# An adaLN attention block: product with Wo as three fp32r terms for 26 of 32 heads

### What does this kernel compute?

```python
mod = (silu(c) @ wmod).reshape(B, 6, 1, -1)       # B = 4, D = 512
sa, ca, ga, sb, cb, gb = ...                        # gates ga, gb are kept at least 0.25 in size
h = layernorm(x) * (1 + ca) + sa                    # x: 4 x 256 x 512, float32
q, k, v = h @ Wq + bq, h @ Wk + bk, h @ Wv + bv     # 512 x 4096: 32 heads of 128
q, k = rms_norm(q, gq), rms_norm(k, gk)             # over all 4096 columns
attn = softmax(q k^T / sqrt(128)) v                 # per head
x = x + ga * (attn @ Wo + bo)                       # Wo: 4096 x 512
h = layernorm(x) * (1 + cb) + sb
x = x + gb * (h @ W^T + bias + lora(h))             # 8 LoRA pairs of rank 16
```

### What does the change do?

For heads 0 to 25 (`TERMS`) the product with Wo is made of three fp32r products. ScalarE writes the output of the head rounded (`oT_hi`) and rounds Wo's rows of that head (`hi_wo`); VectorE makes the rests of both (`lo_o`, `lo_wo`). The two slots for Wo's halves are taken from the eight slots of the value weights, of which six are left from chunk 8 on. The normalisation of the probabilities goes from VectorE to ScalarE (`normalise`); VectorE keeps the reciprocal (`invert`). The sixteen weighings of the late modulations are laid on other steps, with two buffers for their weights instead of one, and the feed-forward weights load later. Heads 26 to 31 are as they were.

```diff
@@ -35,6 +35,9 @@
 BANKS = 4
 WV_SLOTS = 8
 WO_RAW = 4
+WO_SPLIT = 2
+V_SPLIT = WV_SLOTS - WO_SPLIT
+TERMS = 26
 PROBS = 3
 AHEAD = 3
 LEAD = 6
...
@@ -49,9 +52,10 @@
 PIECES = [slice(0, D // 2), slice(D // 2, 3 * D // 4), slice(3 * D // 4, D)]
 
 WHOLE_HI = 5
-MOD_STEP = [2, 8, 14, 20]
-GATE_STEP = MOD_STEP[0] + KT
-GATE_WORK = (12, 13, 18, 19, 24, 25)
+WEIGH_STEP = [2, 3, 4, 6, 7, 8, 10, 11, 12, 14, 15, 16, 18, 19, 20, 22]
+MOD2_STAGES = 2
+GATE_STEP = 7
+GATE_WORK = (23, 24, 25, 26, 27, 27)
 MOD2_WIDTH = D // (2 * KT)
 GATED_WO = H - 3
 STREAM_ORDER = [("k", 0), ("q", 0)] + [(j, p) for p in range(1, PAIRS - 1) for j in "qk"] + [("k", PAIRS - 1), ("q", PAIRS - 1)]
...
@@ -90,6 +94,8 @@
         early = sb("early", [P, 4 * D])
         work = sb("work", [P, 8 * S])
         oT = sb("oT", [P, 2, OWN])
+        oT_hi = sb("oT_hi", [P, 2, OWN], F32R)
+        oT_lo = sb("oT_lo", [P, 2, OWN], F32R)
         rk = sb("rk", [P, S])
         ident = sb("ident", [P, P])
         ones = sb("ones", [P, P])
...
@@ -122,8 +128,8 @@
         hi_chunk = w_hi[:, :].rearrange(chunk, s=WV_SLOTS)
         lo_chunk = w_lo[:, :].rearrange(chunk, s=WV_SLOTS)
         mod_w1 = wv_raw[:, :].rearrange("p (i k m) -> p i k m", i=KT, k=KT)
-        mod_w2 = w_raw[:, 0:KT * D].rearrange("p (k n) -> p k n", k=KT)
-        ffn = w_raw[:, KT * D:2 * KT * D].rearrange("p (k o) -> p k o", k=KT)
+        mod_w2 = [w_raw[:, i * KT * D:(i + 1) * KT * D].rearrange("p (k n) -> p k n", k=KT) for i in range(MOD2_STAGES)]
+        ffn = w_raw[:, 0:KT * D].rearrange("p (k o) -> p k o", k=KT)
         lora_a = w_raw[:, 2 * KT * D:(2 * KT + 1) * D].rearrange("p (k r) -> p k r", k=KT)
         lora_b = w_raw[:, (2 * KT + 1) * D:(2 * KT + 2) * D]
         xn = early[:, 0:2 * D].rearrange("p (t d) -> p t d", t=TT)
...
@@ -200,6 +206,12 @@
         def q_place(n):
             j = n % 2
             return q_bank[j if n < 2 else (n // 2 + 1) % BANKS][:, j * OWN:(j + 1) * OWN]
+
+        def v_slot(c):
+            return c if c < WV_SLOTS else (c - WV_SLOTS) % V_SPLIT
+
+        def wo_slot(n):
+            return V_SPLIT + n % WO_SPLIT
 
         def o_place(n):
             return (o_bank if n + 1 < H else o_last)[:, 0:OWN]
...
@@ -242,12 +254,13 @@
                 sp.dma_start(raw_chunk[:, c % WV_SLOTS], wv[c // KT, :, c % KT]).then_inc(wv_in[c % WV_SLOTS], 16)
 
             def load_wo(n):
-                after(sp, wo_mm, n - WO_RAW + 1)
+                held = n - WO_RAW
+                after(sp, wo_lo if held < TERMS else wo_mm, held + 1)
                 sp.dma_start(wo_raw[:, n % WO_RAW], wo[n * HD:(n + 1) * HD, :]).then_inc(wo_in[n % WO_RAW], 16)
 
             def load_mod2(m):
-                after(sp, mod2_weighed, KT * m)
-                sp.dma_start(mod_w2, wmod_late[m]).then_inc(mod2_in, 16)
+                after(sp, mod2_weighed, KT * (m - MOD2_STAGES + 1))
+                sp.dma_start(mod_w2[m % MOD2_STAGES], wmod_late[m]).then_inc(mod2_in[m % MOD2_STAGES], 16)
 
             for t in range(TT):
                 sp.dma_start(x_sb[:, t, :], x[t * P:(t + 1) * P, :]).then_inc(x_in[t], 16)
...
@@ -271,10 +284,13 @@
             for n in range(H):
                 if n + WV_SLOTS + LEAD < CHUNKS:
                     load_wv(n + WV_SLOTS + LEAD)
-                for m in range(1, 4):
-                    if n == MOD_STEP[m - 1] + KT - 1:
+                if n == 0:
+                    load_mod2(1)
+                for m in range(2, 4):
+                    if n == WEIGH_STEP[KT * (m - 1) - 1]:
                         load_mod2(m)
-                if n == HPG:
+                if n == WEIGH_STEP[3 * KT - 1]:
+                    sp.wait_ge(mod2_weighed, 3 * KT)
                     sp.dma_start(ffn, w_ffn).then_inc(ffn_in, 16)
                 if n == HPG + 1:
                     sp.dma_start(lora_a, lora_a_t).then_inc(lora_in, 16)
...
@@ -344,8 +360,8 @@
                 if c < WV_SLOTS:
                     act.wait_ge(k_mm, PAIRS - SPLIT + c // 2 + 1)
                 else:
-                    act.wait_ge(v_mm, c - WV_SLOTS + 1)
-                nc.scalar.activation(hi_chunk[:, c % WV_SLOTS], raw_chunk[:, c % WV_SLOTS], ACT.Copy).then_inc(wv_hi, 1)
+                    act.wait_ge(v_mm, c - (WV_SLOTS if c < WV_SLOTS + V_SPLIT else V_SPLIT) + 1)
+                nc.scalar.activation(hi_chunk[:, v_slot(c)], raw_chunk[:, c % WV_SLOTS], ACT.Copy).then_inc(wv_hi, 1)
 
             for k in range(KT):
                 affine(k)
...
@@ -400,20 +416,36 @@
             def copy_o(n):
                 act.wait_ge(pv_mm, n + 1)
                 after(act, wo_mm, n - 1)
-                nc.scalar.activation(oT[:, n % 2], o_place(n), ACT.Identity,
-                                     bias=vec[:, VEC_BV, n:n + 1]).then_inc(o_ready, 1)
+                into = (oT_hi if n < TERMS else oT)[:, n % 2]
+                nc.scalar.activation(into, o_place(n), ACT.Identity, bias=vec[:, VEC_BV, n:n + 1]).then_inc(o_ready, 1)
+
+            def hi_wo(n):
+                act.wait_ge(wo_in[n % WO_RAW], 16 * (n // WO_RAW + 1))
+                if n < WO_SPLIT:
+                    act.wait_ge(v_mm, V_SPLIT + n + 1)
+                else:
+                    act.wait_ge(wo_mm, n - WO_SPLIT + 1)
+                nc.scalar.activation(hi_chunk[:, wo_slot(n)], wo_raw[:, n % WO_RAW], ACT.Copy).then_inc(wo_hi, 1)
+
+            def normalise(n):
+                act.wait_ge(inv_done, n + 1)
+                nc.scalar.activation(prob[n % PROBS], prob[n % PROBS], ACT.Copy, scale=rowinv[:, n % 2:n % 2 + 1]).then_inc(prob_ready, 1)
 
             copy_v(0)
             act.wait_ge(rk_mm, 1)
             nc.scalar.activation(rk[:, :], rk_bank[:, 0:S], ACT.Copy).then_inc(rk_ready, 1)
             exp(0)
             exp(1)
+            normalise(0)
+            normalise(1)
+            exp(2)
             copy_pT(0)
-            exp(2)
             hi_wv(7)
             for n in range(H):
                 if n + 1 < H:
                     copy_pT(n + 1)
+                if n + AHEAD - 1 < H:
+                    normalise(n + AHEAD - 1)
                 if n == GATE_STEP + 1:
                     act.wait_ge(gate_mm, 1)
                     nc.scalar.activation(mod_acc[:, L_GA], gate_bank[:, :], ACT.Copy).then_inc(gate_copied, 1)
...
@@ -423,6 +455,8 @@
                     exp(n + AHEAD)
                 if (n + LEAD) % KT == KT - 1 and n + LEAD < CHUNKS:
                     copy_v((n + LEAD) // KT)
+                if n < TERMS:
+                    hi_wo(n)
                 copy_o(n)
 
             nc.scalar.activation(table[:, 3:4], ones[:, 0:1], ACT.Sqrt)
...
@@ -557,8 +591,8 @@
 
             def lo_wv(c):
                 dve.wait_ge(wv_hi, c + 1)
-                s = c % WV_SLOTS
-                nc.vector.tensor_tensor(lo_chunk[:, s], raw_chunk[:, s], hi_chunk[:, s].bitcast(F32), ALU.subtract).then_inc(wv_lo, 1)
+                s = v_slot(c)
+                nc.vector.tensor_tensor(lo_chunk[:, s], raw_chunk[:, c % WV_SLOTS], hi_chunk[:, s].bitcast(F32), ALU.subtract).then_inc(wv_lo, 1)
 
             bias_k(0)
             lo_head(2)
...
@@ -614,25 +648,25 @@
                 dve.wait_ge(max_done, n + 1)
                 nc.vector.tensor_tensor(negmax[:, i:i + 1], rowmax[:, i:i + 1], rms[:, 4, 1:2], ALU.mult).then_inc(negmax_done, 1)
 
-            def normalise(n):
+            def invert(n):
                 i = n % 2
                 dve.wait_ge(exp_done, n + 1)
+                after(dve, prob_ready, n - 1)
                 nc.vector.reciprocal(rowinv[:, i:i + 1], rowsum[:, i:i + 1]).then_inc(inv_done, 1)
-                dve.wait_ge(inv_done, n + 1)
-                nc.vector.tensor_scalar(prob[n % PROBS], prob[n % PROBS], rowinv[:, i:i + 1], None, ALU.mult).then_inc(prob_ready, 1)
 
             def copy_v(g):
                 dve.wait_ge(v_mm, KT * (g + 1))
                 nc.vector.tensor_copy(v[:, g, 1], v_bank[1][:, :]).then_inc(v_copied_dve, 1)
 
             def weigh_mod2(m, k):
+                weights = mod_w2[m % MOD2_STAGES]
                 if k == 0:
-                    dve.wait_ge(mod2_in, 16 * (m + 1))
-                    ins = nc.vector.tensor_scalar(mod_acc[:, m], mod_w2[:, 0], silu[:, 2, 0:1], 1.0 / P if m == L_CB else 0.0,
+                    dve.wait_ge(mod2_in[m % MOD2_STAGES], 16 * (m // MOD2_STAGES + 1))
+                    ins = nc.vector.tensor_scalar(mod_acc[:, m], weights[:, 0], silu[:, 2, 0:1], 1.0 / P if m == L_CB else 0.0,
                                                   ALU.mult, ALU.add)
                 else:
                     dve.wait_ge(mod2_weighed, KT * m + k)
-                    ins = nc.vector.scalar_tensor_tensor(out=mod_acc[:, m], in0=mod_w2[:, k], scalar=silu[:, 2, k:k + 1],
+                    ins = nc.vector.scalar_tensor_tensor(out=mod_acc[:, m], in0=weights[:, k], scalar=silu[:, 2, k:k + 1],
                                                          in1=mod_acc[:, m], op0=ALU.mult, op1=ALU.add)
```

(47 more changed lines are left out.)

### Where does the old version spend its time?

The page is one execution under the profiler, slowest core; times in us unless marked ns, Lnnn a source line. Parts: engine busy times, 40 slices in busy tenths (PEclk is TensorE's granted clock), DMA queues, the critical chain, the costliest instruction groups (busy, mean ns, idle before and its releaser), DMA issues.

```text
span 218.8 us, 3915 instructions; the slowest of 8 cores (215.0 to 218.8 us)
## 1 busy us (share of the span) xinstructions
PE 208.3 (95%) x1320; PEld 178.5 (82%) x1320; DVE 149.3 (68%) x392; ACT 111.4 (51%) x255; POOL 0.9 (0%) x8
## 2 busy tenths in 40 slices
PE   6779969999999999999999999999999999999995
PEld 6669969999999999998877777677777777775974
DVE  2856448787676869956576755686777677656585
ACT  5023353464354545446475656556657575465530
POOL 1000000000000000000000000000000000000000
PEclk9999999999999999999999999999999999999999
DMA  5999796897988797059614599986763942224001
GB/s 139 297 306 308 257 303 190 267 347 205 309 271 252 222 344 235 1 159 157 214 63 137 151 262 221 323 287 211 274 182 109 306 127 67 81 96 144 3 0 48
DMA packets 17155, 43.07 MB, mean 197 GB/s; under 512 B 2160, under 2 KB 2672, under 8 KB 16496
## 3 DMA queue, kind: packets, MB, share of 16 engines
q1 hardware_dynamic: 16992, 42.82, 65.2%
q10 hardware_dynamic: 144, 0.00, 0.0%
HBM read 42.55 MB, written 0.26 MB: 196 GB/s over the span
## 4 chain that ended last, share of the span: by engine, by line
PE 75%; DMA 13%; SPq 5%; DVE 3%; issue 2%; ACT 1%; ACTq 0%; DVEq 0%
PE bank L771 19%; PE bank L826 18%; PE bank L766 11%; PE bank L868 9%; DMA w_raw<-wk 8%; PE bank L860 6%; DMA w_raw<-wmod_late 5%; PE bank L842 5%; PE bank L850 3%; SPq L233 1%; PE bank L904 1%; PE bank L960 1%; PE bank L875 1%; SPq L217 1%; SPq L235 1%
## 5 line engine op out<-in xcount | busy, mean ns | idle before, releaser
L771 PE MATMUL bank<-hcat,w_hi 128*128 128x256 f32 x240 | 44.9, 287 | 1.8 <-DVE w_lo L509 1.8
L826 PE MATMUL bank<-w_hi,hcat 128*128 128x512 f32 x128 | 45.1, 433 | 0.5 <-ACT v L386 0.5
L771 PEld LDWEIGHTS bank<-hcat,w_hi 128*128 128x128 f32 x240 | 37.2, 191 | 2.0 <-DVE w_lo L509 2.0
L771 PE MATMUL bank<-hcat,w_lo 128*128 128x256 f32 x120 | 33.9, 283 | 0.0
L766 PE MATMUL bank<-h,w_raw 128*128 128x128 f32 x256 | 31.0, 275 | 0.0
L766 PEld LDWEIGHTS bank<-h,w_raw 128*128 128x128 f32 x256 | 30.0, 192 | 0.1
L868 PE MATMUL bank<-wo_raw,oT 128*128 128x512 f32 x58 | 29.7, 594 | 0.0
L826 PEld LDWEIGHTS bank<-w_hi,hcat 128*128 128x128 f32 x128 | 23.8, 189 | 5.3 <-DVE w_lo L561 0.9
L612 DVE CUSTOM_DVE_ANT_0 work<-bank,rk 128x256 f32<-128x256 f32 x32 | 13.6, 423 | 18.4 <-PE bank L842 17.0
L826 PE MATMUL bank<-w_lo,hcat 128*128 128x512 f32 x64 | 25.2, 394 | 0.0
L391 ACT ACTIVATE work<-work,negmax,rms 128x256 f32<-128x256 f32 x32 | 19.2, 600 | 10.7 <-DVE negmax L615 10.5
(11 more groups left out here) (137 smaller groups left out, 265.5 us busy)
## 6 DMA issues: line engine op xcount, KB each, us to landing
w_raw<-wq SPq DMA_DIRECT2D x16, 512.0 KB, 5.8
wv_raw<-wv SPq DMA_DIRECT2D x32, 256.0 KB, 6.0
wo_raw<-wo SPq DMA_DIRECT2D x32, 256.0 KB, 3.8
w_raw<-wk SPq DMA_DIRECT2D x14, 512.0 KB, 6.7
w_raw<-wmod_late SPq DMA_DIRECT2D x4, 1024.0 KB, 7.6
wv_raw<-wmod_early SPq DMA_DIRECT2D x3, 512.0 KB, 7.8
w_raw<-wk SPq DMA_DIRECT2D x4, 256.0 KB, 10.8
w_raw<-w_ffn SPq DMA_DIRECT2D x1, 1024.0 KB, 8.2
```

Source lines behind the costliest of these rows:

```text
L771: last = mm(k_place(n), lhs[:, s, n % 2, k, :], hcat[:, k, rhs], start=k == 0 and i == 0, stop=k == KT - 1 and i == 2)
L826: last = mm(v_bank[t][:, :], hcat[:, k, lhs], rhs[:, s], start=k == 0 and i == 0, stop=k == KT - 1 and i == 2)
```

### How fast was the old version?

| | before |
|---|---|
| time, median of 2 runs | 219.47 us (219.22 to 219.72) |
| profiled execution, its own time | 220.58 us |
| span of its slowest core | 218.8 us (all cores: 215.0 to 218.8) |
| TensorE (PE) busy | 208.3 us, 95% |
| VectorE (DVE) busy | 149.3 us, 68% |
| ScalarE (ACT) busy | 111.4 us, 51% |
| DMA | 43.07 MB, mean 197 GB/s |
| granted TensorE clock | full on all cores |

### What happened to the run time?

Change in run time: -1.5%.

The changed kernel takes 215.84 us (median of 11 runs, 214.52 to 217.33), the kernel before 219.18 us in runs beside it. The ratio is 0.9853, with a 95% interval of 0.9822 to 0.9884: 3.3 us or 1.5% faster. The cores' spans went from 215.0 to 218.8 us down to 211.6 to 213.9 us. Medians are of all executions; of the kernel before, four of 23 (222.66 to 249.72 us) and of the kernel with the moves alone one of ten (248.38 us) ran in a slower state of the chip and enter no ratio.

The account below looks back on a forecast made before the run. The prediction took TensorE to set the pace in the head loop, at a new 3.17 us a head. Its terms summed as 219.5 - 4.4 - 0.4 + 0.3 = 215.0 us, range 213.6 to 218.2.

Parts of the forecast that it names:

- The main cause: TensorE in the head loop: three fp32r products (0.69 us) replace one fp32 product (0.86 us), saving 0.17 us a head, 4.4 us.
- The path to slower: ScalarE and VectorE in the head loop: dependent work does not overlap, 3.6 us a head, 225.9 us; slower by over 2%: 0.08.
- the new loop between ScalarE and VectorE: Head loop, output copy through rounding: 3.03 us a head, or 3.5 in every fourth head, with the value copy.
- the margin: Head loop: TensorE needs the low output only over 2 us later, so the late fourth heads are absorbed.
- stumbles: Where the modulations load and where the value projection ends: 0.3 us added.
- The 0.4 us for the modulations: Weighings spread and loaded earlier may return TensorE's 0.49 us idle between 140 and 150 us; 0.4 us subtracted in the sum.

Follow-up runs that it names:

- the kernel with the moves alone: Changed kernel with the product with Wo left as one fp32 product for every head, normalisation move, respread weighings and six value slots kept: 218.41 us, 0.9972 of before.

### Why was the prediction right, and where a term was mis-sized?

**The main cause, right.** The kernel got faster because TensorE, which outside a few steps is never idle in the head loop, does the product with Wo in three fp32r products, 0.23 us apart, instead of one fp32 product of 0.86 us. The head takes 3.187 us instead of 3.345. With the moved normalisation, the respread weighings and the changed buffers but with the product with Wo left in fp32 for every head, the kernel took 218.41 us, 0.9972 of before (0.9939 to 1.0005), and the head 3.345 us. Between that kernel and the changed one lie 2.6 of the 3.3 us, and the head loop went from 97.3 to 94.1 us on all cores: that is the products' part. The other 0.8 us are not clear of zero.

The Trainium skill's page "FP8 and Floating Point Precision" (TensorE Precision Notes) says that true fp32 takes four passes through the array. The trace agrees: 0.86 us is 3.7 times the 0.23 us of one fp32r product, or 4 passes of 0.215 us. By that count three products would spare one pass in four, 0.215 us by estimate; measured was less, 0.158 us a head, because the fp32r products stand 0.23 us apart.

**The path to slower, rightly held unlikely.** The danger was the new loop between ScalarE and VectorE: output copy, its low half, Wo's low half, maxima, exponential, rounding of Wo. The prediction put it at 3.03 us, 3.5 with the value copy, from start to start of records; the full records would have made it 3.6 on average and the kernel 6 us slower. It measured 3.03 and 3.50. The Trainium skill's page "ScalarE: Activation LUTs" (What ACT_TABLE_LOAD costs) has ScalarE's neighbouring instructions overlap by about 93 ns; the trace agrees: the next record starts 0.53 us after a rounding record of 0.61 us, an overlap of 0.08 us.

**What the prediction made too little of: the margin.** It held that every fourth head, where the loop of ScalarE and VectorE takes 3.5 us because the value copy comes in, would be absorbed, as TensorE needs the low half of the output only over 2 us later. In the steady stretch these heads are absorbed, but the 2 us were not there: in the profiled execution the low half was done only 0.45 to 1.8 us before TensorE's next product with the values (heads 0 to 24). And that loop's average is 3.14 us against TensorE's 3.187; the prediction's own figures, 3.03 three times and 3.5 once, make 3.15 against its 3.17. With one of the three products left out, TensorE had 6.0 us less to do, and the head loop got only 1.1 us shorter. The change stopped 0.04 us a head short of where it would have turned from one bound into another.

**The mis-sized term: stumbles.** The sum was 219.5 - 4.4 - 0.4 + 0.3 = 215.0 us; measured were 215.84, 3.3 us less than before instead of 4.5. The prediction gave a gain of over 2% the larger chance, 0.49, and one within 2% 0.43; it was 1.5%. The saving was 0.158 us a head, not 0.17: 4.1 us instead of 4.4. The stumbles, put at 0.3 us, are 0.9 us by the trace: 0.3 in step 2 and 0.6 in steps 26 and 27 (step n runs from the transposes of head n+1 to those of head n+2). Step 2 is not where the modulations load, as the prediction had it: a new group of values waits there for ScalarE's value copy, and with the normalisation back on VectorE, or with the product with Wo in fp32, the 0.3 us were gone. In steps 26 and 27 the value projection has ended, as the prediction said, and TensorE's step is only 1.8 us, while rounding, output copy and low half of head 25 still stand in line. With that head left in fp32 the two steps took 3.98 us instead of 4.45, and the loop 93.6 instead of 94.1 us. With the measured sizes, and nothing for the modulations, the sum is 219.18 - 4.1 + 0.9 = 216.0 us against 215.84.

**The 0.4 us for the modulations, half right.** Loading and weighing them otherwise took away a stall of up to 0.7 us in the loop, but only three of eight cores had it (and one had 0.1). In the kernel with the moves alone all eight loops took 97.3 us. That kernel's time was 0.8 us under that of the kernel before, but the interval reaches to no difference: the effect on the slowest core is not clear of zero.

**Not needed.** Moving the normalisation to ScalarE was not what made room. With it back on VectorE the head took the same 3.187 us, the loop the same 94.1 us, and the kernel 216.58 us (0.981 to 0.9955 of before), which is not told apart from the changed kernel's 0.9853. Step 2 got 0.3 us shorter and step 26 0.25 us longer. VectorE was then busy up to 9.7 of 10 us, which still hid behind TensorE.

### What carries over to other kernels?

Where one engine is never idle, price its shorter work from start to start, and then write down the loop that the freed work makes between the other engines, also start to start: that loop, not their busy share, says how much of the next saving will arrive. Ask separately for the steps where the bounding engine's work ends before the helpers' does; splitting one unit fewer there can be the better kernel. A move that makes room on an engine brought nothing measurable here, because that engine's loop was not the bound.

### What did the runs show of the hardware?

- ScalarE takes longer than VectorE for the same normalisation of 128x256 in SBUF: 503 ns in the changed kernel against 353 ns in the kernel before. The Trainium skill's page "ScalarE: Activation LUTs" (What ACT_TABLE_LOAD costs) gives 186 ns plus 0.833 ns an element, and 93 ns for a scale read from memory, which by estimate is 492 ns: the trace agrees.
- The head loop repeats to 0.05 us on all eight cores of the changed kernel (one execution). The spans of 211.6 to 213.9 us part before the loop: its first transposes start at 103.0 us on core 0 and 105.33 us on core 4, and that 2.3 us is the whole difference of these two. A comparison of loops therefore shows tenths of a microsecond that the time of the slowest core does not.
